# An LSTM's elementwise work: from GpSimd to slots between VectorE's operations

## The diff under test

The LSTM's 64 elementwise operations leave GpSimd's program for a generator in VectorE's; `sweep` takes, for each of its 4 segments, the slots after which the generator is advanced by one operation. Four more are issued around the compare. The loop over sweeps two and three is written out, since their slots differ, and the compare moves from stage 1 to stage 4 in TensorE's order.

```diff
-        CMP_BEFORE = 1
+        CMP_BEFORE = 4
...
-            def hidden(q, p, s, nw, ng, L):
-                pool.wait_ge(tanh_done, LANES * q + L + 1)
...
-                pool.tensor_tensor(dst, o, tc, ALU.mult).then_inc(h_done, 1)
-
-            for q, (p, s, nw, ng, n0) in enumerate(stages):
-                for L in lanes:
...
-                    pool.wait_ge(gate_read, n0 + L * ng + (2 if s == 0 else 3))
-                    if s == 0:
-                        pool.tensor_tensor(c, gi, gg, ALU.mult).then_inc(c_done, 1)
-                    else:
-                        pool.tensor_tensor(gi, gi, gg, ALU.mult).then_inc(c_mul, 1)
-                        pool.tensor_tensor(c, gf, c, ALU.mult).then_inc(c_mul, 1)
-                        muls += 2
-                        pool.wait_ge(c_mul, muls)
-                        pool.tensor_tensor(c, c, gi, ALU.add).then_inc(c_done, 1)
-                    if L > 0:
-                        hidden(q, p, s, nw, ng, L - 1)
-                hidden(q, p, s, nw, ng, LANES - 1)
...
+            def recurrence():
+
+                muls = 0
+                for q, (p, s, nw, ng, n0) in enumerate(stages):
+                    w = GB * nw
+                    for L in lanes:
+                        c = cell[L][:, 0:w]
+                        gi, gg, gf = (gates[L][:, k, 0:w] for k in range(3))
+                        v.wait_ge(gate_read, n0 + L * ng + 2)
+                        if s == 0:
+                            v.tensor_tensor(c, gi, gg, ALU.mult).then_inc(c_done, 1)
+                            yield
+                            continue
+                        v.tensor_tensor(gi, gi, gg, ALU.mult).then_inc(c_mul, 1)
+                        yield
+                        v.wait_ge(gate_read, n0 + L * ng + 3)
+                        v.tensor_tensor(c, gf, c, ALU.mult).then_inc(c_mul, 1)
+                        yield
+                        muls += 2
+                        v.wait_ge(c_mul, muls)
+                        v.tensor_tensor(c, c, gi, ALU.add).then_inc(c_done, 1)
+                        yield
+                    for L in lanes:
+                        o, tc = gates[L][:, ng - 1, 0:w], tanhc[L][:, 0:w]
...
+                        v.wait_ge(tanh_done, LANES * q + L + 1)
+                        v.tensor_tensor(dst, o, tc, ALU.mult).then_inc(h_done, 1)
+                        yield
+
+            lstm = recurrence()
...
-            def sweep():
+            def sweep(lstm_slots):
...
+                        if slot in lstm_slots[s_]:
+                            next(lstm)
...
-            link = sweep()
+            link = sweep(((12,), (4, 5, 11), (4, 5, 11, 12), (6, 7, 8, 9, 10, 11, 12, 14)))
...
             v.tensor_scalar(gam[:, :], iota_f[:, :], cnt[:, 0:1], None, ALU.is_ge).then_inc(cmp_ready, 1)
+            next(lstm)
+            next(lstm)
             v.wait_ge(cmp_summed, 1)
             step(v.tensor_scalar(onehot[:, :], bank[3][:, 0:N], -1.0, iota_p[:, :], ALU.add, ALU.is_equal))
             v.sem_inc(cmp_ready, 1)
+            next(lstm)
+            next(lstm)
             v.wait_ge(cmp_summed, 2)
...
-            with v.Fori(0, SWEEPS):
+            SPREAD, SHORT = (4, 5, 6, 7, 11, 12, 13, 14), (4, 5, 11, 12)
+            for slots in ((SPREAD, SPREAD, SHORT, ()), (SPREAD, SPREAD, SPREAD, ())):
...
-                inner = sweep()
+                inner = sweep(slots)
```

More of the change, by code:

```diff
@@ L31 @@
 REFINE = 2
-SWEEPS = 2
 LN_EPS = 1e-5
@@ L427, in _ @@
                 pool.tensor_tensor(norm2[:, :], sumsq4[:, :], half_col[:, :], ALU.pow).then_inc(norm_done, 1)
-            muls = 0
-            def hidden(q, p, s, nw, ng, L):
-                pool.wait_ge(tanh_done, LANES * q + L + 1)
-                o, tc = gates[L][:, ng - 1, 0:GB * nw], tanhc[L][:, 0:GB * nw]
-                if s < p - 1:
-                    dst = hprev[L][:, 0:GB * nw]
-                else:
-                    dst = windows(p, L, s)
-                    o, tc = (a.rearrange("p (b w) -> p b w", w=nw) for a in (o, tc))
-                pool.tensor_tensor(dst, o, tc, ALU.mult).then_inc(h_done, 1)
-            for q, (p, s, nw, ng, n0) in enumerate(stages):
-                for L in lanes:
-                    c = cell[L][:, 0:GB * nw]
-                    gi, gg, gf = (gates[L][:, k, 0:GB * nw] for k in range(3))
-                    pool.wait_ge(gate_read, n0 + L * ng + (2 if s == 0 else 3))
-                    if s == 0:
-                        pool.tensor_tensor(c, gi, gg, ALU.mult).then_inc(c_done, 1)
-                    else:
-                        pool.tensor_tensor(gi, gi, gg, ALU.mult).then_inc(c_mul, 1)
-                        pool.tensor_tensor(c, gf, c, ALU.mult).then_inc(c_mul, 1)
-                        muls += 2
-                        pool.wait_ge(c_mul, muls)
-                        pool.tensor_tensor(c, c, gi, ALU.add).then_inc(c_done, 1)
-                    if L > 0:
-                        hidden(q, p, s, nw, ng, L - 1)
-                hidden(q, p, s, nw, ng, LANES - 1)
             def root(i, L):
@@ L910, in _ @@
             step(v.tensor_scalar(shifts[:, :], steps_f[:, :], FIRST_STEP, es[:, 3:4], ALU.mult, ALU.add))
+            def recurrence():
[21 more added lines that the diff above has]
+                        o, tc = gates[L][:, ng - 1, 0:w], tanhc[L][:, 0:w]
+                        if s < p - 1:
+                            dst = hprev[L][:, 0:w]
+                        else:
+                            dst = windows(p, L, s)
+                            o, tc = (a.rearrange("p (b w) -> p b w", w=nw) for a in (o, tc))
+                        v.wait_ge(tanh_done, LANES * q + L + 1)
+                        v.tensor_tensor(dst, o, tc, ALU.mult).then_inc(h_done, 1)
+                        yield
+            lstm = recurrence()
             class Link:
@@ L1067, in _ @@
                 link.end()
+            assert next(lstm, None) is None
             v.tensor_scalar(es[:, 18:19], es[:, 2:3], -1.0, None, ALU.mult)
```

## The program it belongs to

```python
def step(carry, x_t):                       # layer 0, for p = 1..4, over windows of p nodes
    h, c = carry
    g = x_t @ Wih.T + h @ Whh.T + bias
    i, f, gg, o = jnp.split(g, 4, axis=-1)
    c = jax.nn.sigmoid(f) * c + jax.nn.sigmoid(i) * jnp.tanh(gg)
    h = jax.nn.sigmoid(o) * jnp.tanh(c)
    return ((h, c), None)
...
L_norm = d_inv_sqrt[:, None] * L * d_inv_sqrt[None, :]     # layer 1
_, U = jnp.linalg.eigh(L_norm)
agg = jnp.einsum('mn,bnd->bmd', U.T, features)
```

## The kernel as it stood

| | |
|---|---|
| median of 3 runs | 502.0 us (499.94 to 503.5) |
| profiled execution | 503.41 us |
| its span, slowest core | 501.6 us (cores 497.0 to 501.6) |
| VectorE (DVE) busy | 443.4 us, 88% |
| TensorE (PE) busy | 240.8 us, 48% |
| ScalarE (ACT) busy | 163.1 us, 33% |
| GpSimd (POOL) busy | 130.6 us, 26% |
| chain that ended last | DVE 77%, PE 10%, issue 5%, POOL 5%, ACT 2% |

### Its profile

One profiled execution on the slowest core, in us unless ns is written; L12 is line 12 of the kernel. 1 busy time (PEld: TensorE's weight loads), 2 busy tenths in 40 slices (PEclk: granted clock), 3 DMA queues, 4 the chain that ended last, 5 costly groups with the idle time before them and its releaser, 6 DMA issues.

```text
span 501.6 us, 6494 instructions; the slowest of 8 cores (497.0 to 501.6 us)
## 1 busy us (share of the span) xinstructions
PE 240.8 (48%) x964; PEld 188.7 (38%) x964; DVE 443.4 (88%) x3219; ACT 163.1 (33%) x725; POOL 130.6 (26%) x231
## 2 busy tenths in 40 slices
PE   3345555555434444343322326028879400379983
PEld 1233333433323333232222222016868400267973
DVE  5999999999999999999999999979989999984455
ACT  1344434344444343332323225005444300004233
POOL 4222222222222222222222322105555400012301
PEclk9999999999999999999999999558789755558887
DMA  6500000000000000000000000000000000000001
GB/s 155 129 2 1 1 1 1 1 1 0 1 1 2 1 1 1 1 1 1 2 1 1 1 1 1 0 1 1 1 1 1 1 0 1 0 1 1 1 0 42
DMA packets 5149, 4.48 MB, mean 9 GB/s; under 512 B 466, under 2 KB 4084, under 8 KB 5108
## 3 DMA queue, kind: packets, MB, share of 16 engines
q1 hardware_dynamic: 5108, 4.08, 3.3%
HBM read 3.56 MB, written 0.52 MB: 8 GB/s over the span
## 4 chain that ended last, share of the span: by engine, by line
DVE 77%; PE 10%; issue 5%; POOL 5%; ACT 2%; DVEq 1%; POOLq 0%; ACTq 0%
DVE junk_v L862 6%; DVE xrow L869 6%; DVE terms L1011 5%; DVE BQ L798 5%; POOL norm L427 5%; DVE polys L1016 4%; DVE hc L853 4%; DVE BQ L802 3%; DVE hc L847 3%; DVE inv_gam L840 3%; PE bank L665 3%; DVE zt L826 3%; DVE dxs L833 3%; DVE hc L856 2%; DVE hc L837 2%
## 5 line engine op out<-in xcount | busy, mean ns | idle before, releaser
L574 PE MATMUL bank<-BQ,prod 128*128 128x127 f32 (+62 forms) x252 | 86.9, 442 | 167.0 <-DVE zt L826 167.0
L574 PEld LDWEIGHTS bank<-BQ,prod 128*128 128x128 f32 x252 | 63.1, 311 | 195.4 <-DVE zt L826 194.3
L427 POOL TENSOR_TENSOR norm<-sumsq,half_col 128x1 f32<-128x1 f32 x126 | 72.6, 576 | 219.4 <-ACT junk_a L299 120.9
L302 ACT ACTIVATE junk_t<-xrow 128x126 f32<-128x126 f32 (+62 forms) x126 | 31.2, 247 | 84.0 <-DVE xrow L869 84.0
L607 PE MATMUL bank<-hid,WihT 128*128 128x128 f32 (+3 forms) x144 | 42.8, 460 | 7.4 <-POOL hid L440 5.8
L299 ACT ACTIVATE junk_a<-xrow 128x127 f32<-128x127 f32 (+62 forms) x63 | 17.8, 283 | 83.9 <-DVE xrow L869 82.8
L334 ACT ACTIVATE gates<-bank,b_col 128x128 f32<-128x128 f32 (+3 forms) x72 | 26.4, 426 | 46.4 <-PE bank L607 29.2
L607 PEld LDWEIGHTS bank<-hid,WihT 128*128 128x128 f32 x144 | 31.7, 242 | 14.8 <-POOL hid L440 6.4
L862 DVE SCALAR_TENSOR_TENSOR junk_v<-bank,hc,xrow 128x127 f32<-128x127 f32 (+62 forms) x126 | 35.8, 284 | 0.0
L802 DVE SCALAR_TENSOR_TENSOR BQ<-xrow,upd,BQ 128x127 f32<-128x127 f32 (+62 forms) x126 | 35.4, 281 | 0.0
L869 DVE SCALAR_TENSOR_TENSOR xrow<-xrow,hc,bank 128x127 f32<-128x127 f32 (+62 forms) x126 | 35.3, 280 | 0.0
(11 more groups left out here) (377 smaller groups left out, 697.0 us busy)
## 6 DMA issues: line engine op xcount, KB each, us to landing
xs<-in_x SPq DMA_DIRECT2D x2, 256.0 KB, 3.9
out<-wnat SPq DMA_DIRECT2D x4, 128.0 KB, 2.1
W_sb<-in_L_gnn_W SPq DMA_DIRECT2D x1, 192.0 KB, 3.6
Wqkv_sb<-in_L_gnn_Wqkv SPq DMA_DIRECT2D x1, 192.0 KB, 3.8
Wg_sb<-in_L_gnn_Wg SPq DMA_DIRECT2D x2, 64.0 KB
W_sb<-in_L_gnn_W SPq DMA_DIRECT2D x2, 64.0 KB, 2.8
adj_sb<-in_adj SPq DMA_DIRECT2D x1, 64.0 KB, 2.0
Wo_sb<-in_L_gnn_Wo SPq DMA_DIRECT2D x1, 64.0 KB, 3.0
```

The costliest lines, as they stand in the source:

```text
L302: act.activation(junk_t[:, q + 1:N], xrow[k % 2][:, q + 1:N], ACT.Square, accum_out=tail[:, :])\
L427: pool.tensor_tensor(norm2[:, :], sumsq4[:, :], half_col[:, :], ALU.pow).then_inc(norm_done, 1)
L574: pe.matmul(bank_y[k % 2][:, q:N], prod[:, z:z + 1].broadcast_to([N, N]), BQ[:, 0, q:N], start=True, stop=True)\
```

## Timing with the edit

The kernel now needs 1.3% less time.

The kernel after took 496.26 us (median of 4 runs, 493.69 to 497.24) against 501.12 us (4 runs of the kernel before, 499.94 to 503.5): a ratio of 0.987, 95% interval 0.9839 to 0.9901. The profiled spans of the slowest cores, 501.6 and 495.4 us, differ by 6.2 us. One thing is needed to read the two differences: in both kernels the layers at the end of a core take 43.6 us with a granted TensorE clock of 1.00 in their middle, or 46.9 to 47.2 us with 0.84, on cores that change from run to run; both profiled cores have the longer kind, so the spans compare like with like, while the medians mix the kinds.

What follows compares the result with a forecast made beforehand. VectorE's three back-to-back Sturm sweeps were taken to bound the stage. Removing GpSimd's lengthening and some loop time (-23), adding operations (+9) and waits (+4) gave -10 us, hence 491.5 us, range 486 to 498.

Steps and rivals of the forecast that it cites:

- the 10 us that the sum gave: Whole kernel: predicted gain, -23 + 9 + 4 = -10 us, hence 491.5 us.
- GpSimd lengthens VectorE by about 22 us: VectorE's three Sturm sweeps: GpSimd's 64 LSTM operations running beside them lengthen VectorE's by about 22 us, which goes.
- the clean sweep: One VectorE Sturm sweep while GpSimd is quiet, read from the trace before as 22.8 us.
- The operations cost VectorE about 9 us: The 64 operations added in gaps between VectorE's dependent ones: 0.08 to 0.48 us each by width, 9 us.
- The waits cost about 4 us: VectorE now waits in order for gates and tanh: about 1 us per stage, some 4 us in all.
- the flat 1 us per stage: Second lane's gates come some 4.4 us after first lane's hidden state; slots leave about 3.5: about 1 us.
- The loop's turn gives perhaps 1 us: Loop over sweeps two and three: perhaps 1 us of it goes along with GpSimd's lengthening.
- The strongest way to slower: Every recurrent stage stalls VectorE 3 us or more, PE and ScalarE answering late: about 507 us; chance of slower 0.04.

## Looking back

### Why the prediction was right, and which term was too small

The forecast was 491.5 us in a range of 486 to 498; 496.26 was measured, with the direction right and the gain about half of the 10 us that the sum gave (4.9 us between the medians, 6.2 between the profiled spans). Taken from the 502.0 us of before, 10 us would give 492.0, half a microsecond above the forecast. The range held because it was wide enough for a term of twice its size. The main cause of the gain is that GpSimd no longer runs beside VectorE's sweeps: the three sweeps took 90.2 us with its 64 operations at full width and 68.4 us with the same operations one column wide. Of these 21.8 us the change gives back 16.4: 8.35 as operations on VectorE, 8.0 as waits for gates.

**GpSimd lengthens VectorE by about 22 us: right.** The prediction took this from the difference between clean and busy stretches of the trace before; with GpSimd's operations cut to one column the sweeps took 21.8 us less, 22.7 to 22.8 us each, as the clean sweep had been read. The trace before shows how it happens (timeline, GpSimd and VectorE):

```profile
310.17 1.38 POOL L448 TENSOR_TENSOR cell<-gates 128x512 f32<-128x512 f32 x1 [10.51 <-ACT gates L334]
310.20 0.22 DVE L1011 TENSOR_TENSOR terms<-wnat,polys 128x64 f32<-128x64 f32 x1
310.45 1.14 DVE L1016 TENSOR_TENSOR polys<-terms 128x32 f32<-128x32 f32 x1
...
370.11 0.54 POOL L450 TENSOR_TENSOR gates<-gates 128x168 f32<-128x168 f32 x1 [1.27 <-ACT gates L334]
...
370.19 0.38 DVE L1034 TENSOR_SCALAR_CACHE_REDUCE cmpb<-cmpb 128x128 f32<-128x128 f32 x1
```

The `polys` that starts at 310.45 beside GpSimd's operation takes 1.14 us instead of some 0.19, and ends at 311.59, just behind GpSimd's end at 311.55: by these times it is held until GpSimd is through. Not every operation beside GpSimd is: the `terms` at 310.20, which also has two inputs and starts 0.03 us behind GpSimd's operation in these rows, keeps its 0.22 us. The count at 370.19, which reads one tensor, keeps its 0.38 us beside GpSimd, the same as in the kernel after (0.381 us in the mean). The Trainium skill, page "SBUF — State Buffer", section "Who interferes with whom", states this: a VectorE instruction with two SBUF inputs contends with a GpSimd instruction that reads SBUF, one with at most one input outside the two-port modes does not. The trace agrees on both halves (1.14 against 0.19 us, and 0.38 us unchanged).

**The operations cost VectorE about 9 us: right.** With all 64 on VectorE, on scratch tiles and without the waits for ScalarE, the sweeps took 76.7 us, 8.35 more than the 68.4 us beside narrow operations. A 128-wide filler cost 0.08 us between dependent operations, though it shows 0.29 us of busy time. The trace after shows how: the filler at 373.34 starts before the `terms` of 373.20 has ended (373.42), and the `polys` that needs the `terms` starts at 373.54, before the filler has ended (373.63). The Trainium skill, "GPSIMD Engine Reference", section "Key points", holds VectorE to be about twice as fast at elementwise work; here the 128-wide sum of the cell took 0.511 us on GpSimd and 0.288 on VectorE, 1.8 times.

**The waits cost about 4 us: too small by half.** They cost 8.0 us: the sweeps went from 84.8 to 76.7 us when the same operations waited for no gate and no tanh. The term that was too small is the flat 1 us per stage, read from one stage in the steady run of the kernel before; in the stages there whose rows give the 4.4 us that it used, TensorE had its full clock (1.00 from 381 to 395 us). Six stages use the hidden state of the one before, so even at 1 us each it could have been 6 us. Seven waits show in the trace after, 6.8 us of idle time. Five of them, of 0.34 to 0.89 us, are within the 1 us read ahead; the other two are 2.03 and 1.89 us long, and ahead of both TensorE worked at half clock.

The wait of 1.89 us is in the second segment of sweep three, behind an idle stretch of 10 us. With 30 more matmuls put into that stretch it fell to between 0.98 and 1.20 us on the seven cores where the clock was still at 1.00 when TensorE resumed, and stayed at 1.89 on the eighth, where it had fallen before.

The wait of 2.03 us is in the first segment of sweep two: TensorE takes up the stage only behind the compare, and slot 7 asks for the second lane's gates before they are there. By the rows the clock has a part here too; no run tested it. Busy time by stretch (PEclk, the granted clock, is the third number from the end), and the timeline of TensorE and VectorE, after, slowest core:

```profile
334.00:343.00 9.00, 6.38 (x22) 5.57 (x22) 7.42 (x41) 1.98 (x7) 0.00 (x0) 0.50 0.00 0
...
339.20 2.61 PE L577 MATMUL bank<-hid,WihT 128*128 128x168 f32 x8 [0.45 <-DVEq L1066]
341.61 2.27 PE L584 MATMUL bank<-hprev,WhhT 128*128 128x168 f32 x8
343.72 1.97 PE L577 MATMUL bank<-hid,WihT 128*128 128x168 f32 x8
345.53 1.31 PE L584 MATMUL bank<-hprev,WhhT 128*128 128x168 f32 x8
...
346.81 0.33 DVE L897 TENSOR_TENSOR gates<-gates 128x168 f32<-128x168 f32 x1 [2.03 <-ACT gates L333]
```

The first lane's matmuls (339.20 and 341.61) ran at half clock almost throughout and took 1.6 us more than the second lane's same ones at full clock. By these rows I estimate about 1.6 us for the clock, of the 2.5 us that VectorE waited in this stage (0.49 for the first lane's gates and 2.03 for the second's). On the eight cores of this run the stage's waits grow from 2.13 to 2.80 us as the first lane's matmuls take from 3.90 to 4.64 us.

**The loop's turn gives perhaps 1 us: nothing that the time shows.** With only the loop written out and the compare moved the turn took 0.6 us less, and the time was 1.0009 of before, with an interval of 0.9978 to 1.004 that is too wide to show 0.6 us.

**The strongest way to slower, 3 us or more of wait in every recurrent stage (a stage that uses the hidden state of the one before), did not come.** The longest wait was 2.0 us, and the longest sum of a stage 2.5 us.

The sum with the measured terms is -21.8 + 8.35 + 8.0 - 0.8 = -6.2 us, the difference between the two profiled spans. That it closes is no test of its own, since the terms are differences between the same four traces; what supports it is that the 68.4 and 76.7 us were forecast before they were measured (68 to 71, and about 78).

### What to carry to other kernels

Work that is handed to GpSimd is not free while VectorE runs operations with two tensor inputs: compare the same VectorE operation in stretches with and without GpSimd before calling it off the critical path. On a chain of small dependent VectorE operations, independent ones can be slipped in for far less than their busy time, here 0.08 of 0.29 us. But the engine that takes over work takes over its waits too, here 8.0 us on VectorE: read the latency of each stage where its slot will fall, also behind a barrier or a pause of TensorE, not only in the steady run, and see which clock TensorE has there.

### What the runs showed of the hardware

GpSimd operations of one column (most of them 0.18 to 0.39 us in the trace) cost VectorE nothing that can be seen: the sweeps beside them took 22.7 to 22.8 us, as clean ones, while with a 512-wide one beside it a 0.19 us operation took 1.14 us. After a pause of only 2.4 to 3.1 us behind some 18 us of unbroken matmuls (the last 11 us or more at a clock of 1.00), TensorE's granted clock still went to half, 1.2 GHz: on one core (4), 1.2 us into a pause of 2.4 us, and on the other seven only after work had resumed.
